# Two of the eight expert units of a sequence returned by adding transfers into an array in memory

**Trace summary.** The page is one execution under the profiler, slowest core; times in us unless marked ns, Lnnn a source line. Parts: engine busy times, 40 slices in busy tenths (PEclk is TensorE's granted clock), DMA queues, the critical chain, the costliest instruction groups (busy, mean ns, idle before and its releaser), DMA issues. The chain is left out here.

```text
span 1266.5 us, 27968 instructions
## 1 busy us (share of the span) xinstructions
PE 934.1 (74%) x10758; PEld 731.7 (58%) x10758; DVE 970.8 (77%) x2130; ACT 664.0 (52%) x1225; POOL 772.1 (61%) x414
## 2 busy tenths in 40 slices
PE   3565230299997488999899999999899830189998
PEld 1221030199996256666666667666666630079997
DVE  5589778578776567788988888788988768667776
ACT  2686340033332377777777877777777650033332
POOL 0265230254440599999999999999999111064540
PEclk9789555599998789999999999999999955589999
DMA  8000020133330159999999999999999801043441
GB/s 313 2 0 1 1 71 0 31 70 58 62 62 1 50 113 160 171 168 182 168 176 183 177 168 178 168 174 175 166 181 171 151 19 54 4 81 62 77 80 46
DMA packets 356388, 132.11 MB, mean 104 GB/s; under 512 B 329504, under 2 KB 346912, under 8 KB 356000
## 3 DMA queue, kind: packets, MB, share of 16 engines
q1 hardware_dynamic: 352160, 121.40, 53.6%
q0 software_dynamic: 4096, 8.92, 3.8%
HBM read 18.84 MB, written 6.55 MB: 20 GB/s over the span
## 5 line engine op out<-in xcount | busy, mean ns | idle before, releaser
L918 POOL DMA_INDIRECT xg<-xn,idx x128 | 143.7, 1123 | 231.4 <-POOLq L107 109.5
L1252 PE MATMUL psO<-v_hi,pT_hi 128*128 128x128 f16 x1152 | 203.9, 221 | 24.6 <-DMA pT_lo<-p_lo 22.2
L1252 PE MATMUL psO<-v_hi,pT_lo 128*128 128x128 f16 x1152 | 203.7, 221 | 0.0
L1252 PE MATMUL psO<-v_lo,pT_hi 128*128 128x128 f16 x1152 | 203.7, 221 | 0.0
L1260 DVE TENSOR_REDUCE nmax<-psS 128x1 f32<-128x1024 f32 (+7 forms) x256 | 182.7, 751 | 22.9 <-PE psS L1203 22.8
L1305 ACT ACTIVATE psS<-psS,nmax 128x1024 f32<-128x1024 f32 (+7 forms) x256 | 184.2, 723 | 13.7 <-DVE nmax L1260 13.6
L1268 DVE TENSOR_TENSOR p_lo<-psS,p_hi 128x1024 f16<-128x1024 f32 x144 | 173.5, 1205 | 0.0
L1313 ACT ACTIVATE p_hi<-psS 128x1024 f16<-128x1024 f32 x144 | 147.2, 1022 | 10.6 <-DMA pT_lo<-p_lo 10.2
L1201 PE MATMUL psS<-qk_hi,qk_hi 128*128 128x512 f16 (+3 forms) x384 | 126.6, 330 | 25.5 <-POOL qk_lo L1479 16.6
L1470 POOL TENSOR_TENSOR turned<-straight,cos 128x1024 f32<-128x1024 f32 x48 | 112.9, 2352 | 49.0 <-ACT straight L1322 49.0
L1252 PEld LDWEIGHTS psO<-v_hi,pT_hi 128*128 128x128 f16 x1152 | 113.8, 99 | 40.0 <-DMA pT_lo<-p_lo 30.6
(11 more groups left out here) (226 smaller groups left out, 2713.0 us busy)
## 6 DMA issues: line engine op xcount, KB each, us to landing
swapped<-straight SPq DMA_DIRECT2D x96, 256.0 KB, 4.3
xn<-rows SPq DMA_DIRECT2D x8, 544.0 KB, 3.4
w_raw<-in_w SPq DMA_DIRECT2D x2, 2048.0 KB, 10.3
pT_lo<-p_lo SPq DMA_TRANSPOSE x144, 3.6
x<-in_x SPq DMA_DIRECT2D x4, 512.0 KB, 5.6
xg<-xn,idx POOLq DMA_INDIRECT x128, 2.9
xgT<-xg SPq DMA_TRANSPOSE x128
pT_hi<-p_hi SPq DMA_TRANSPOSE x128, 4.1
```

The lines of the kernel that those rows point to most:

```text
L918: pool.indirect_dma_start(xg[n % XB][:, c, :], None, xn_dram, bass.IndirectOffsetOnAxis(ap=idx[:, c, n:n + 1], axis=0)).then_inc(s_xg[n % ...
L1252: last = pe.matmul(psO[:, z * P:(z + 1) * P], p[:, at + i, :], v[r][:, i, cols], start=(i == 0 and m == 0), stop=(i == q and m == 2))
```

**Old kernel.**

| what | value |
|---|---|
| time, median of 3 runs | 1266.5 us (1266.39 to 1269.11) |
| the profiled execution: its own time, its span | 1268.26 us, 1266.5 us |
| TensorE, VectorE, ScalarE, GpSimd busy, share of the span | 74%, 77%, 52%, 61% |
| TensorE matmuls busy, 262 to 380 us (118 us; part of the first expert stage) | 115.33 us, granted clock 1.00 |
| the same, 1182 to 1214 us (32 us; second expert stage) | 31.12 us, granted clock 1.00 |
| VectorE and GpSimd busy, 1182 to 1214 us | 24.94 us, 15.95 us |
| 16 transfer engines, mean busy share, 1182 to 1214 us | 0.42 |

**Reference program.**

```python
def _L0_ffn_ref(x, gate_w, w1, w2):
    N, T, D = (4, 512, 128)
    NUM_EXPERTS = 8; EXPERT_CAP = 2.0
    ...
    n, t, d = x.shape                                  # 4, 1024, 128
    k = int(EXPERT_CAP * t / NUM_EXPERTS)              # 256
    scores = jnp.einsum('ntd,de->nte', x, gate_w)
    probs = jnp.transpose(jax.nn.softmax(scores, axis=-1), (0, 2, 1))
    g, m = jax.lax.top_k(probs, k)
    xin = jax.vmap(lambda xb, mb: xb[mb])(x, m)
    h = jax.nn.gelu(jnp.einsum('nekd,edf->nekf', xin, w1))
    h = jnp.einsum('nekf,efd->nekd', h, w2)
    weighted = g[..., None] * h
    flat_idx = (m + jnp.arange(n, dtype=m.dtype)[:, None, None] * t).reshape(-1)
    out = jnp.zeros((n * t, d), dtype=jnp.float32).at[flat_idx].add(weighted.reshape(-1, d))
    return out.reshape(n, t, d).astype(jnp.bfloat16)

x = L0_attn_a_x                                        # (4, 1024, 128)
x = x + _L0_attn_a_ref(_layernorm(x), ...)
x = x + _L0_ffn_ref(_layernorm(x), gate_w, w1, w2)
x = x + _L0_attn_b_ref(_layernorm(x), ...)
x = x + _L0_ffn_ref(_layernorm(x), gate_w, w1, w2)
```

**Change tried.** Units 1 and 4 of each sequence (`SENT`) no longer get a `place` matrix, `y_hi`, `y_lo` and place products. ScalarE writes their weighted rows in full precision (`weighed`), and GpSimd sends them by indirect transfers that add into an array `sums` in memory, each unit after the one before it has landed. The array is cleared in the routing stage, from a tile of zeros. SyncE loads a sequence's part of it, and VectorE adds it to `psA` where it copied `psA` before.

```diff
...
@@ -593,6 +593,7 @@
         whole, coarse, fine = sb("whole", [P, T * ROWS]), sb("coarse", [P, T * ROWS], F16), sb("fine", [P, T * ROWS], F16)
         is_coarse, moved = (sb(n, [P, B, T * E, COARSE], F16) for n in ("is_coarse", "moved"))
         is_fine = sb("is_fine", [P, B, T * E, FINE], F16)
+        zeros = sb("zeros", [P, S])
         psT = [ps(f"psT{i}", [P, S]) for i in range(2)]
         psL, psC, psK = (ps(n, [P, 512]) for n in ("psL", "psC", "psK"))
         lists = psL[:, 0:GROUPS * QUARTERS * COARSE].rearrange("p (g q c) -> p g q c", g=GROUPS, q=QUARTERS)
@@ -603,7 +604,8 @@
         s_xn, s_sub, s_exp, s_pairs, s_gates = sem("xn_dram"), sem("sub"), sem("exp"), sem("pairs"), sem("gates_in_rows")
         s_high, s_low = sem("rows_high"), sem("rows_low")
         s_key, s_cnt, s_count = sem("key"), sem("cnt"), sem("count")
-        s_slot, s_back, s_moved, s_listed, s_token = sem("slot"), sem("slots_back"), sem("moved"), sem("listed"), sem("token")
+        s_slot, s_back, s_moved, s_listed = sem("slot"), sem("slots_back"), sem("moved"), sem("listed")
+        s_zeros, s_cleared = sem("zeros"), sem("sums_cleared")
         xn_tiles = xn_dram.rearrange("(t p) c -> p t c", p=P)
         rounds = net.steps_of // TRIES
 
@@ -624,11 +626,16 @@
         with nc.Block() as block:
             @block.sync
             def _(sp):
+                need(sp, s_zeros, 1)
+                for b in range(B):
+                    sp.dma_start(sum_dram.rearrange("(t p) c -> p t c", p=P)[:, b * T:(b + 1) * T, :],
+                                 zeros[:].rearrange("p (t c) -> p t c", t=T)).then_inc(s_cleared, 16)
                 for b in range(B):
                     need(sp, s_low, b + 1)
                     need(sp, s_gates, b + 1)
                     sp.dma_start(xn_tiles[:, b * T:(b + 1) * T, :], rows[:, b * T:(b + 1) * T, :]).then_inc(s_xn, 16)
                 need(sp, s_xn, 16 * B)
+                need(sp, s_cleared, 16 * B)
 
             @block.tensor
             def _(pe):
@@ -689,6 +696,7 @@
             @block.gpsimd
             def _(pool):
 
+                nc.gpsimd.memset(zeros[:], 0.0).then_inc(s_zeros, 1)
                 need(pool, s_pairs, 1)
                 for b in range(B):
                     tiles = slice(b * T, (b + 1) * T)
@@ -869,13 +877,23 @@
                 settle()
 
 
-def ffn_experts(net, xn_dram, idx, token, out):
+def ffn_experts(net, xn_dram, sum_dram, idx, token, out):
 
     nc, w = net.nc, net.w
     LOOK = 2
     XB, TB = 6, 4
     UNITS = B * E
     HALF_T = T // 2
+    SENT = frozenset(n for n in range(UNITS) if n % E in (1, 4))
+
+    def sent(n):
+
+        return sum(i in SENT for i in range(n))
+
+    def placed(n):
+
+        return n - sent(n)
+
     with ExitStack() as ctx:
         sb, ps, sem = net.makers(ctx)
         xg = [sb(f"xg{i}", [P, CH, ROW]) for i in range(XB)]
@@ -885,6 +903,8 @@
         y_hi, y_lo = ([sb(f"y_{n}{i}", [P, CH, P], F16) for i in range(2)] for n in ("hi", "lo"))
 
         place = [sb(f"place{i}", [P, CH, S], F16) for i in range(2)]
+        weighed = [sb(f"weighed{i}", [P, CH, P]) for i in range(2)]
+        sums = sb("sums", [P, T, P])
         rounded = [sb(f"rounded{i}", [P, HALF_T, P], BF16) for i in range(2)]
         psH = [ps(f"psH{i}", [P, FC * CAP]) for i in range(2)]
         psY = [ps(f"psY{i}", [P, 512]) for i in range(2)]
@@ -893,6 +913,8 @@
         s_turned, s_h, s_gelu = [sem(f"turned{i}") for i in range(TB)], sem("h"), sem("gelu")
         s_hhi, s_hlo, s_y, s_yhi, s_ylo = sem("hid_hi"), sem("hid_lo"), sem("y"), sem("y_hi"), sem("y_lo")
         s_place, s_back, s_round, s_added, s_out = sem("place"), sem("rows_back"), sem("rounded"), sem("added"), sem("stored")
+        s_weighed, s_sums = sem("weighed"), sem("sums_loaded")
+        s_sent = [sem(f"sent{i}", swdge=True) for i in range(2)]
 
         def need(eng, s, n):
 
@@ -902,6 +924,19 @@
         def y_bank(n, c):
 
             return psY[n % 2][:, c * P:(c + 1) * P]
+
+        def y_taken(eng, n):
+
+            if n in SENT:
+                need(eng, s_weighed, CH * sent(n + 1))
+            elif n >= 0:
+                need(eng, s_ylo, placed(n + 1))
+
+        def all_sent(eng, k):
+
+            for i in range(2):
+                if (k + 1 - i) // 2:
+                    eng.wait_ge(s_sent[i], 16 * CH * ((k + 1 - i) // 2))
 
         def weight(n, c):
 
@@ -912,12 +947,22 @@
             @block.gpsimd
             def _(pool):
 
-                for n in range(UNITS):
-                    need(pool, s_ylo, n - XB + 1)
+                def send(n):
+                    k = sent(n)
+                    all_sent(pool, k)
                     for c in range(CH):
-                        pool.indirect_dma_start(xg[n % XB][:, c, :], None, xn_dram,
-                                                bass.IndirectOffsetOnAxis(ap=idx[:, c, n:n + 1], axis=0)
-                                                ).then_inc(s_xg[n % XB], 16)
+                        pool.indirect_dma_start(sum_dram, bass.IndirectOffsetOnAxis(ap=idx[:, c, n:n + 1], axis=0),
+                                                weighed[k % 2][:, c, :], None, compute_op=ALU.add).then_inc(s_sent[k % 2], 16)
+
+                for n in range(UNITS + XB):
+                    y_taken(pool, n - XB)
+                    if n < UNITS:
+                        for c in range(CH):
+                            pool.indirect_dma_start(xg[n % XB][:, c, :], None, xn_dram,
+                                                    bass.IndirectOffsetOnAxis(ap=idx[:, c, n:n + 1], axis=0)
+                                                    ).then_inc(s_xg[n % XB], 16)
+                    if n - XB in SENT:
+                        send(n - XB)
 
             @block.tensor
             def _(pe):
@@ -934,7 +979,7 @@
 
                 def down(n):
                     need(pe, s_hlo, n + 1)
-                    need(pe, s_ylo, n - 1)
+                    y_taken(pe, n - 2)
                     for c in range(CH):
                         for f in range(FC):
                             col = (n % E * FC + f) * P
@@ -945,20 +990,21 @@
                     last.then_inc(s_y, 1)
 
                 def back(n):
-                    b, u = divmod(n, E)
-                    need(pe, s_ylo, n + 1)
-                    need(pe, s_place, n + 1)
+                    b, j = n // E, placed(n)
+                    first, last_one = j == placed(b * E), j + 1 == placed((b + 1) * E)
+                    need(pe, s_ylo, j + 1)
+                    need(pe, s_place, j + 1)
                     for h in range(2):
-                        if u == 0:
+                        if first:
                             need(pe, s_round, 2 * (b - 1) + h + 1)
                         for t in range(HALF_T):
                             at = (h * HALF_T + t) * P
                             for c in range(CH):
                                 for i, r in enumerate((y_hi, y_lo)):
 
-                                    last = pe.matmul(psA[h][:, t * P:(t + 1) * P], place[n % 2][:, c, at:at + P],
-                                                     r[n % 2][:, c, :], start=(u == 0 and t == 0 and c == 0 and i == 0),
-                                                     stop=(u == E - 1 and c == CH - 1 and i == 1), skip_group_check=True)
+                                    last = pe.matmul(psA[h][:, t * P:(t + 1) * P], place[j % 2][:, c, at:at + P],
+                                                     r[j % 2][:, c, :], start=(first and t == 0 and c == 0 and i == 0),
+                                                     stop=(last_one and c == CH - 1 and i == 1), skip_group_check=True)
                         last.then_inc(s_back, 1)
 
                 for n in range(LOOK):
@@ -967,7 +1013,7 @@
                     down(n)
                     if n + LOOK < UNITS:
                         up(n + LOOK)
-                    if n:
+                    if n and n - 1 not in SENT:
                         back(n - 1)
                 back(UNITS - 1)
 
@@ -980,16 +1026,29 @@
                                          scale=1.0 / WS).then_inc(s_gelu, 1)
 
                 def weigh(n):
+                    j = placed(n)
                     need(act, s_y, n + 1)
-                    need(act, s_back, 2 * (n - 1))
+                    need(act, s_back, 2 * (j - 1))
                     for c in range(CH):
-                        nc.scalar.activation(y_hi[n % 2][:, c, :], y_bank(n, c), ACT.Copy,
+                        nc.scalar.activation(y_hi[j % 2][:, c, :], y_bank(n, c), ACT.Copy,
                                              scale=weight(n, c)).then_inc(s_yhi, 1)
+
+                def weigh_whole(n):
+                    k = sent(n)
+                    need(act, s_y, n + 1)
+                    if k >= 2:
+                        act.wait_ge(s_sent[k % 2], 16 * CH * (k // 2))
+                    for c in range(CH):
```

(52 more changed lines are left out.)

**Estimate beforehand.** The prediction took TensorE to bound the kernel in the expert stages: 1266.5 us, less 28.6 for place products and 4 at borders, plus 8 for stalls and 1 for clearing and semaphores, gives 1243 us, range 1234 to 1260.

**Outcome.** Faster: a run takes 1.7% less time than it did.

| | before | after |
|---|---|---|
| time, median | 1267.2 us (4 runs, 1266.39 to 1269.11) | 1244.4 us (4 runs, 1242.06 to 1250.44) |
| ratio of after to before | | 0.9828, 95% interval 0.9804 to 0.9853 |
| span of the profiled execution | 1266.5 us | 1243.1 us (its own time 1245.09 us) |
| first expert stage | 149.4 us | 137.1 us |
| second expert stage | 148.5 us | 134.3 us |

The account below looks back on a forecast made before the run.

Parts of the forecast that it names:

- both costs: Added to the time: 8 us for TensorE stalls in the expert stages, about 1 us for clearing the array and more semaphores.
- Gross saving: Expert stages: 16 of 64 units lose place products, 16 x 1.79 = 28.6 us, plus some 4 us at sequence borders.
- The border waits shrink by 4 us: Sequence borders: the sent next unit's place masks, 0.88 us of VectorE, go, giving back some 4 us of TensorE waits.
- 8 us of stalls: Expert stages: TensorE stalls from late gathers and transposes behind the loads of the sums, 8 us together.
- The stall named first: Expert stages: TensorE stalls from late gathers, part of the 8 us, with no size of its own.
- About 1 us outside the stages: Clearing the array in the routing stage, whose length VectorE sets, and more semaphores: about 1 us.
- The sum: Whole kernel: 1266.5 - 28.6 - 4 + 8 + 1 = 1243 us.
- The way to the other side: Expert stages: sends occupy GpSimd or their queue far longer than gathers; 40 us, about 1275 us; slower by over 0.2%: 0.10.
- The other half of this worry: Expert stages: each sent unit waits for the previous one to land, with gathers behind it; part of the 40 us case.

**Why the prediction was right.**

The forecast was 1243 us, and the kernel took 1244.4 us, and 1250.6 us in a second set of runs; both are in the range of 1234 to 1260. **The main cause of the gain is the one named**: TensorE sets the length of an expert stage, and 16 of 64 sets of place products leave its path. With these products alone cut to 2 of 32 matmuls per unit, VectorE's work kept and nothing sent, the kernel took 0.9837 of the time before, about what the whole change gave (0.9828). That the sum came within a microsecond or two is partly luck: the saving and both costs were each put too low, and in the second set of runs the gain was only 18 us.

- *Gross saving, 28.6 us of place products and some 4 us at the borders of sequences.* It measured 35.3 us in the two stages, from 297.9 to 262.6 us, when the changed kernel ran without its adding transfers. Of this, 28.6 us are the products by their durations and 5.3 us the border waits, which went entirely; the last 1.4 us I have not traced. The products alone don't give 28.6: with only them cut, the stages were 21.0 us shorter, where 26.9 us of matmuls were gone. In the chain of waits TensorE then waited for VectorE, whose place masks stood ahead of the splits `hid_hi` and `hid_lo` of the next units. So the other part of the gain needs the masks and `y_lo` of the sent units gone from VectorE too, which the prediction counted only at the borders. This is argued from that chain and from the difference of the two kernels; no run took VectorE's work away alone.
- *The border waits shrink by 4 us.* This failed in the changed kernel: they were 6.6 us in one trace and 9.9 us in the other, where they were 5.3 us. The copies of `psA` did get free of the masks, but the new load of the sums took the place. It is queued behind the transposes of unit 3 of the next sequence, these wait for their gather, and the gather waits behind two sends. VectorE waited up to 2.7 us for the load in the first trace and up to 3.3 us in the second. With the sums neither loaded nor added, or loaded one unit earlier, these waits were zero.
- *With the sends GpSimd has 20 x 1.42 = 28.4 us of work per sequence, within 31.9 us of TensorE; 8 us of stalls.* GpSimd's time was priced too low, and so were the stalls. A send took 1.77 us and not the 1.12 us of a gather, so a sequence came to some 31.4 us of GpSimd, and its run-ahead was gone. Without the sends the stages were 8.8 us shorter than in the first trace and 13.1 us shorter than in the second. The stall named first, gathers too late for the up products, was only 0.7 and 1.7 us of it. Most was the late load at the borders, 6.6 and 9.9 us. The load is not all, though: with the sums neither loaded nor added the stages were still 3.3 us longer than without sends, and with the load one unit earlier 5.1 us longer, 3.5 us of it TensorE's waits for late transposes.
- *About 1 us outside the stages, for clearing the array and for semaphores.* The first trace has 3.1 us more there and the second 5.1 us. The clearing isn't the cause: without the adding transfers, but with the array cleared, the rest of the span was 968.7 us, where it was 968.6 us before. The five traces of kernels with adding transfers have 971.6 to 973.7 us, the three without them 967.5 to 968.7 us. Of the difference, 0.6 to 1.0 us stands in all five between the end of the first expert stage and the first matmul of the second attention; the rest is not traced to a cause.
- *The sum:* 35.3 us off, 8.8 us back in the stages, 3.1 us back outside: 23.4 us of the span, against the 23.5 us forecast. In the second trace the same three are 35.3, 13.1 and 5.1 us, which leaves 17.1 us.
- *The way to the other side* was that adding transfers hold GpSimd longer than gathers, at a cost of 40 us where the sum has 8. The mechanism is real and was near. With three units of eight sent instead of two, the kernel took 0.9932 of the time before: 8 more sets of place products were gone, and yet it was slower than with two units, since the chain of waits ran along GpSimd for most of the second stage, and TensorE waited 25.7 us for transposes. The other half of this worry, that each unit waits for the one before to land, hardly came true: GpSimd waited 5.2 us for that ahead of sends with three units, and no such wait shows with two. With two units GpSimd's 31.4 us just fit into TensorE's 31.9 us, and stretches of the chain of waits run along it already, as from 1112.7 to 1137.0 us.

What stays open is why the changed kernel took 0.9828 of the time before in one set of runs and 0.9853 in the other. Their intervals overlap, and the border waits and a stretch of clock (below) differ between the two traces.

**What to carry to other kernels.**

Work taken from the busiest engine is worth what the next chain leaves of it. Here the matmuls alone gave 21 us of 26.9; the stages became 35.3 us shorter only in a kernel in which VectorE no longer built the masks and `y_lo` of these units either, and which sent nothing. When the work moves to an engine with idle time, add up that engine's time per period by the new operation's own duration and its issue time; once it comes near the period, its run-ahead is gone, and whatever is queued behind it comes late. A new transfer that closes a group should not be queued behind transfers of the next group which themselves wait for the loaded engine.

**What the runs showed of the hardware.**

An adding indirect transfer of 128 rows of 512 bytes took GpSimd 1.57 us at the least and 1.77 to 1.89 us on the mean, a gather of 128 rows of 544 bytes 0.94 us at the least and 1.09 to 1.21 us on the mean. In the kernel with three units sent per sequence the adding transfer landed 3.3 to 5.2 us after its issue, median 3.7 us, against a median of 2.6 us for a gather in the same trace. The wait of a pair of sends for the pair before it to land shows in no trace with two units sent; with three, GpSimd waited for it twice ahead of sends, 5.2 us in all.

TensorE's granted clock in the opening of the second attention is not the same from run to run. In the first trace of the changed kernel it was back at 2.4 GHz in this stretch, in the second it stayed at 1.2 GHz. First trace, then second, same stretches:

```profile
410.00:415.00 5.00, 2.53 (x10) 0.63 (x9) 5.00 (x9) 2.15 (x4) 2.34 (x1) 0.96 0.32 71
415.00:420.00 5.00, 2.52 (x14) 1.36 (x14) 0.24 (x2) 2.45 (x4) 3.38 (x2) 1.00 0.51 138
```
```profile
410.00:415.00 5.00, 3.15 (x7) 0.69 (x8) 2.87 (x9) 1.61 (x3) 2.35 (x1) 0.50 0.26 52
415.00:420.00 5.00, 3.62 (x9) 0.81 (x8) 0.00 (x0) 1.19 (x2) 3.08 (x3) 0.50 0.56 154
```

From its first matmul to its first score product this opening took 43.7 us in the one and 47.7 us in the other. TensorE was busy 2 to 3 us of 5 ahead of both. That is 4 us of spread between two traces of one and the same kernel. Of the eight traces, three have 47.7 to 47.9 us, all of kernels with adding transfers; the other five, among them two of such kernels, have 43.7 to 44.0 us. Whether the transfers make the slower opening more likely is not shown. The Trainium skill, "TensorE: Matmul & The Clock Gate", section "What's actually happening", states that the throttled clock is the default and that activity releases it. The first trace of the changed kernel agrees around its second expert stage: from 1090 to 1103 us TensorE did nothing at a granted clock of 0.50, from 1103 to 1107 us it was busy 3.87 us of 4 at 0.54, and from 1107 to 1237 us it was busy 125.97 us of 130 at 1.00.
